# A padded copy of the last row tile of a bias matrix as the source of the sweeps that read it

### What is the reference?

```python
# layer 0
h = maximum(layernorm(x), 0)
adj_hat = adj + eye(n)
d = (adj_hat.sum(1) + 1e-08) ** -0.5
x = x + relu((d[:, None] * adj_hat * d[None, :]) @ h @ w0)
# layer 1: q, k, v are (128 heads, 3327, 8)
h = maximum(layernorm(x), 0)
a = einsum('dnh,dmh->dnm', q, k) * scale + adj + adj
a = softmax(a, axis=2)
x = x + einsum('dnm,dmh->dnh', a, v).reshape(n, 1024) @ Wo.T
```

### What does the change do?

The first pass also stores the last row tile whole, 128 rows by 3328 columns with its padding, in a new DRAM tensor `adj_last`. In the third stage the bias tile of the last row tile is read from there, 128 rows, in place of 127 rows of `adj` (three column chunks) or of `adj_tail` (the fourth chunk). The load that reuses the first row buffer waits for this store. All other loads stay as they are.

```diff
+    last_t = dram("adj_last", (P, NP), fp32)
...
             def max_bias(sp, x, gi):
 
                 c, t = gi // 2, gi % 2
-                r0 = x * 256 + t * P
-                n = min(P, N - r0)
-                src = adj[r0:r0 + n, c * 2 * XC:(c + 1) * 2 * XC] if c < 3 else adj_tail[r0:r0 + n, :]
-                sp.dma_start(adj_row[gi % 4][0:n], src).then_inc(s_ar[gi % 4], 16)
+                rows, cols = slice(x * 256 + t * P, x * 256 + (t + 1) * P), slice(c * 2 * XC, (c + 1) * 2 * XC)
+                src = adj_last[:, cols] if 2 * x + t == NT - 1 else adj[rows, cols] if c < 3 else adj_tail[rows, :]
+                sp.dma_start(adj_row[gi % 4][:], src).then_inc(s_ar[gi % 4], 16)
...
                         for i in range(NT):
                             t = NT - 1 - i
                             if i >= RB:
+                                wait(sp, s_tz, 16)
                                 wait(sp, s_deg, i - RB + 1)
                                 wait(sp, s_tl[i % RB], 16 * (i // RB))
                             load(t, False)
...
                             act.wait_ge(*loads_until(t, False))
+                            if t == NT - 1:
+                                act.dma_start(adj_last[:, :], row[s][:]).then_inc(s_tz, 16)
                             act.dma_start(adj_tail[t * P:(t + 1) * P, :], row[s][:, 6 * XC:8 * XC]).then_inc(s_tl[s], 16)
```

More of the change, by code:

```diff
@@ L73, in graph_layers_kernel @@
     oh_t = dram("out_planes", (H + 1, GP), fp32)
-    adj_tail, adjT, v_rows = tail_t.ap(), adjT_t.ap(), v_t.ap()
+    adj_tail, adj_last, adjT, v_rows = tail_t.ap(), last_t.ap(), adjT_t.ap(), v_t.ap()
     x1_t = dram("x_after_0", (NP, F), fp32)
@@ L304, in graph_layers_kernel @@
                 s_tl = [sem(f"s_tl{i}") for i in range(RB)]
+                s_tz = sem("s_tz")
                 s_deg = sem("s_deg")
```

### What did one profiled run look like?

The page is one execution under the profiler, slowest core; times in us unless marked ns, Lnnn a source line. Parts: engine busy times, 40 slices in busy tenths (PEclk is TensorE's granted clock), DMA queues, the critical chain, the costliest instruction groups (busy, mean ns, idle before and its releaser), DMA issues. The chain is left out here.

```text
span 15168.2 us, 431040 instructions
## 1 busy us (share of the span) xinstructions
PE 14069.4 (93%) x143755; PEld 4966.8 (33%) x143755; DVE 13846.2 (91%) x27616; ACT 13443.1 (89%) x30440; POOL 326.8 (2%) x945
## 2 busy tenths in 40 slices
PE   4879999999999999999999999999999999999996
PEld 2523333333333333333333333333333333333324
DVE  5579999999999999999999999999999999999972
ACT  1269999999999999999999999999999999999993
POOL 1100000000000000000000000000000000000000
PEclk9989999999999999999999999999999999999997
DMA  8965655546565554646555554655555565655542
GB/s 280 249 139 129 138 135 127 139 123 142 123 144 132 129 138 126 140 123 144 134 134 133 125 137 125 141 133 134 135 126 139 125 142 128 139 134 130 136 100 60
DMA packets 2074067, 2082.36 MB, mean 137 GB/s; under 512 B 817866, under 2 KB 1826769, under 8 KB 2065649
## 3 DMA queue, kind: packets, MB, share of 16 engines
q1 hardware_dynamic: 2041166, 2042.86, 55.8%
q10 hardware_dynamic: 30752, 11.93, 0.3%
HBM read 1922.02 MB, written 132.05 MB: 135 GB/s over the span
## 5 line engine op out<-in xcount | busy, mean ns | idle before, releaser
L235 DVE CUSTOM_DVE_ANT_0 X<-X,adj_row 128x832 f32<-128x832 f32 x13312 | 13315.5, 1047 | 580.3 <-DMA adj_row<-in_adj 228.3
L986 ACT ACTIVATE prob<-S 128x416 f32<-128x416 f32 x26624 | 11904.9, 518 | 727.3 <-PE S L1057 544.7
L1057 PE MATMUL S<-q_blk,k_res 52*128 52x416 f16 x26624 | 6941.8, 347 | 85.3 <-ACT S L975 52.0
L257 PE MATMUL X<-mk,mq 40*128 40x416 f16 x26624 | 6346.4, 348 | 566.8 <-DVE m_part L235 537.9
L1078 PE MATMUL O<-prob,v_pad 128*32 128x208 f32 (+1 forms) x87376 | 6811.5, 393 | 2.6
L1057 PEld LDWEIGHTS S<-q_blk,k_res 52*128 52x128 f16 x26624 | 2212.1, 93 | 4348.1 <-ACT S L975 1453.3
L1078 PEld LDWEIGHTS O<-prob,v_pad 128*32 128x32 f32 x87376 | 1841.5, 109 | 2614.8 <-issue 2105.7
L257 PEld LDWEIGHTS X<-mk,mq 40*128 40x128 f16 x26624 | 1593.9, 93 | 2664.7 <-DVE m_part L235 2200.7
L235 DVE DVE_READ_ACCUMULATOR2_ANT m_part<- 128x1 f32 x13312 | 1870.1, 140 | 0.0
L975 ACT ACTIVATE S<-adj_key 128x416 f32<-128x416 f32 x3328 | 1756.4, 528 | 89.7 <-issue 54.4
L207 POOL TENSOR_SCALAR m_neg<-m_full 128x16 f32<-128x16 f32 x208 | 52.5, 252 | 13551.4 <-DVE m_full L218 13551.2
(11 more groups left out here) (88 smaller groups left out, 1200.5 us busy)
## 6 DMA issues: line engine op xcount, KB each, us to landing
adj_key<-adj_by_key SPq DMA_DIRECT2D x3328, 208.0 KB, 3.5
adj_row<-in_adj SPq DMA_DIRECT2D x1200, 416.0 KB, 3.6
mk<-k_planes SPq DMA_DIRECT2D x1664, 104.0 KB
adj_row<-adj_tail SPq DMA_DIRECT2D x400, 416.0 KB, 3.5
mk<-k_planes SPq DMA_DIRECT2D x1664, 52.0 KB
row<-in_adj SPq DMA_DIRECT2D x47, 1663.5 KB, 8.4
adj_by_key<-aT SPq DMA_DIRECT2D x26, 1664.0 KB, 11.4
q_planes<-q_parts SPq DMA_DIRECT2D x26, 1024.0 KB, 15.0
```

The source lines that it names most:

```text
L235: nc.vector.tensor_tensor_reduce(out=x_, in0=x_, in1=adj_row[gi % 4][:].rearrange("p (a b) -> p a b", a=2), scale=1.0, scalar=LOW, op0=ALU ...
L257: done = nc.tensor.matmul(X[u % 2][:, rg, 0:XC], mq[x % 3][base:base + XR, d, t * P:(t + 1) * P], mk[c % 3][base:base + XR, d, :], start=T ...
L986: nc.scalar.activation(prob[c % QR][:, d % 4, :], S[b][:, 0:WB], ACT.Exp, scale=2.0).then_inc(s_e[b], 1)
L1057: nc.tensor.matmul(S[b][:, 0:WB], k_res[base:base + KR, d // 2, s * P:(s + 1) * P], q_blk[n % 2][base:base + KR, d // 2, :], start=False, ...
```

### How fast was the old version?

| | before |
|---|---|
| median of 3 runs | 15153.69 us (15135.03 to 15157.76) |
| the profiled execution's own time | 15170.23 us |
| its span | 15168.2 us |
| TensorE matmuls busy | 14069.4 us, 93% of the span |
| VectorE busy | 13846.2 us, 91% |
| ScalarE busy | 13443.1 us, 89% |
| VectorE sweep (L235), 13312 of them | 13315.5 us, 1047 ns each |
| ScalarE exponential (L986), 26624 of them | 11904.9 us, 518 ns each |
| mean granted TensorE clock | 0.968 |

### Did it help?

Run time went down by 3.0%.

| | before | after |
|---|---|---|
| median | 15155.73 us (4 runs) | 14695.31 us (4 runs, 14689.12 to 14706.27) |
| ratio | | 0.9699, 95% interval 0.9682 to 0.9716 |
| span of the profiled execution | 15168.2 us | 14687.1 us |
| mean granted TensorE clock | 0.968 | 0.987 |

A forecast was written before the change was run, and what follows sets the result against it. The prediction took VectorE's sweeps to set the third stage's pace, with gaps at the end of each group of heads. From 15154 us it took 395 for those gaps and added 8 for the store: 14767 us, range 14700 to 14870.

The forecast's parts named there:

- VectorE sets the pace there: Third stage, undisturbed stretch: VectorE busy 10.00 of 10 us, ScalarE 9.81, so any gap in the sweeps lengthens the run.
- A transfer spread over few engines, not a lack of bandwidth: Third-stage 127-row bias loads: DMA only 0.35 busy during waits, 0.52 undisturbed; 128 rows should land like the others.
- The strongest way to the other side: Group ends: queued keys and queries make 128 rows land as late as 127; 15162 us; chance of "same" 0.04.
- The loss of all groups was taken from one: Third-stage group ends: VectorE loses 25.25 us from 7610 to 7740 us, 404 us in 16 groups, taken as 395.
- an ordinary seam between groups: Third-stage group ends: a little of the 404 us was held to remain there, so 395 us was taken.
- The store of the copy: First pass, DMA already at 0.93: one added 1.7 MB store costs about 5 us, up to 15; taken as 8.
- the recovery: Around the third-stage bias waits of 328.2 us: more is lost as TensorE refills at a granted clock of 0.53 to 0.83.

### Why was the prediction right in its cause and short in its size?

**The main cause is shown.** The gain comes from the row count of 64 bias loads. A load of 127 rows runs on one DMA engine (6.3% of 16 engines busy, 25 GB/s), so it takes some 17 us by itself, and the sync engine's next issue takes up to 12.0 us behind it. One such load alone would be in time, since it is asked for some 24 us ahead, and the first of the four in a group is not waited for. Behind it the loads come late: in the group whose timeline was read, two of the next three land some 27 us after their issue and one is issued too late. So VectorE, which sets the pace of the third stage, waits three times in each of 16 groups. With the stored copy kept and 127 of its rows read, the kernel took 15149.24 us, as slow as the 15147.77 us of the kernel before beside it; with the old sources and the load cut into 112 and 15 rows it took 14705.03 us, against 14695.31 us for the change. With 126 rows it took 14701.18 us. So it is neither the new source nor the padding as such. The row count as the cause is shown by these runs; how one narrow load makes the next ones late is read from one group's timeline and was not tested apart.

**VectorE sets the pace there: right.** The prediction read this from stretches in which VectorE is busy for 10.00 of 10 us. After the change it is busy for 59.92 of 60 us at the seam of a group, and the seam costs nothing that can be seen.

**A transfer spread over few engines, not a lack of bandwidth: right.** It was an inference from a DMA share of 0.35 during the waits. The share of one engine while such a load ran alone, and the cut into 112 and 15 rows, bear it out. What the prediction did not see is that the narrow load's own 17 us fit into the lead, so that the harm comes from what stands behind it; that much is read from the timeline. The strongest way to the other side, that keys and queries of the next group hold up the loads and 128 rows would land as late as 127, fell with the result and with the cut: those neighbours were unchanged, and the loads were on time.

**The loss of all groups was taken from one, and losses outside it were put at nothing: this step failed.** The prediction forecast a gain of 387 us, and the medians gave 460.4. It took one stretch of 130 us at the end of one group, in which VectorE stood idle for 25.25 us, times 16, and took 9 us off for an ordinary seam between groups: 395 us. In stretches of 20 us over the whole stage, the 16 seams of the kernel before lose 434 us, 27.1 us each, from 20 (the last, without the stretch in which the stage ends) to 29.7 us; the one that was picked is the smallest but for that last one. And there is no ordinary seam to take off: after the change no stretch at a seam loses over 1 us, but for the one in which the stage ends. That makes the term 39 us too small. Put right, with the store below, the sum would give 14722 us, still inside the range; the rest of the miss lies in terms that the sum did not have.

**Smaller terms.** The store of the copy was charged with 8 us. The first pass ends at 184.29 us in place of 182.67 (the start of the scaling by the degrees, VectorE), 1.6 us later, so that was 6 us too much. Three terms were missing. VectorE is busy for 13826.2 us in place of 13846.2, with as many instructions. The sweeps alone did not get shorter (13315.5 us before, 13316.7 after). What fell, by 18.8 us, is the time of the sweeps together with the short read of the maximum behind each (0.14 us; 13471.8 us before, 13453.0 after): a sweep that follows at once covers the read, and before a gap its end stands bare, so a gap costs a little more than its idle time. Some 13 us more are waits of the sweeps away from the seams, and 6.9 us VectorE's wait before the last stage.

**The sum, between the two profiled spans.** VectorE's waits for bias tiles fell from 328.2 to 14.4 us, 313.8 us, of which 306.8 us are the 48 waits of the last row tile and 7.0 us the one at the start of the stage; its waits for TensorE in the same sweeps from 227.7 to 86.8 us, 140.9 us; its busy time by 20.0 us; its wait before the last stage by 6.9 us. That is 481.6 us, less 1.6 us for the first pass, against 481.1 us measured. The 7.0 us are hardly the change's: that wait is 15.7 us with 127 rows of the copy and 14.0 to 16.5 us in the other kernels, so the 21.4 us belong to the profiled execution of the kernel before, which was above its median. The waits for bias tiles alone are two thirds of the sum. Nearly a third is the recovery: the prediction had it in view, but its one stretch gave it too little. After a gap of 11 us TensorE's matmuls took 0.52 us in place of 0.35 and VectorE waited for them. With 127 rows of the copy read the waits for TensorE stood at 224.1 us, and with 112 and 15 rows at 95.2 us, so they come and go with the late loads. How much of them is the lower clock and how much the refilling of the order between the engines was not separated.

The result, 14695.31 us, lies 5 us below the range of 14700 to 14870 us. The range reached 103 us above the forecast of 14767 us and 67 us below it, though nothing showed that the one picked group was a large or a typical one.

### What carries over to other kernels?

Look at the partition count of every load, not only at its bytes: a last tile of 127 rows can move on a single DMA engine, and padding it, or cutting it into 112 and 15 rows, puts it right; the cut needs no extra tensor and was within 10 us of the padded copy here. Where a stall comes back once per outer round, add it up over all rounds, and count with it what follows in its wake on the other engines. And a narrow load may do its harm without being late itself: look at what the issuing engine wanted to issue behind it.

### What did the runs show of the hardware?

- A narrow load holds up the engine that issues: the issue of the load behind a 127-row load took up to 12.0 us before, 12.2 us with 127 rows of the copy, at most 2.8 us after the change and 3.2 us with 122 rows.
- Issued while a 127-row load was under way, a 128-row load took 10.2 us to land, against a median of 3.6 us; that it waited on the narrow one was not tested.
- The rate followed the number of busy engines: 25 GB/s at 6.3% of 16 engines with 127 rows, 50 GB/s at 12.4% with 122 rows.
- Four stretches that lie away from the seams, about three groups apart, lose 7 to 13 us of VectorE each, 34 us in all, before and 7 to 8 us each, 29 us in all, after; their cause was not looked for.
